# Two GNN layers on one core: the running states of the first layer's scan kept in two PSUM banks

## The chip, the cores and the metric

One Trainium2 chip, one of its cores. The metric is the device time of one launch in microseconds (us); lower is better. Engines are named as in the profile: PE is TensorE (PEld its weight loads), DVE is VectorE, ACT is ScalarE, POOL is GpSimd, SP is SyncE.

## The reference

A graph has 6250 nodes with 256 features and 200000 edges, sorted by destination. Two layers run one after the other, each behind a layer norm and a relu and with a residual sum:

```
h = relu(layernorm(x))
theta = (h[dst] - h[src]) @ theta_w.T + theta_b
e = relu(theta + h[src] @ phi_w.T + phi_b)
x = x + segment_max(e, dst)                          # layer 0

h = relu(layernorm(x))
aggr = segment_sum(edge_weight * h[src'], dst') + (1 + eps) * h
h2 = relu(relu(aggr @ W1 + b1) @ W2 + b2)
x = x + normalise(h2) * scale + offset               # layer 1
```

Layer 1 reads the edges the other way round (its rows are `src`, its columns `dst`), so its edge list has to be sorted by `src` first.

## The kernel before

**Tables.** A prologue turns x into a table of 6272 rows (`table_b`) with what an edge's source contributes. After it come two edge loops of the same build, one for each layer, with a node stage behind each.

**The edge loop of layer 0.** The 200000 edges lie in 128 partitions of 1563 consecutive edges (CP = 1563). Column k is the k-th edge of each partition. For each column POOL issues an indirect DMA that gathers 128 rows of `table_b` into a ring of 16 slots, `gring` (L489), in batches of four columns; batch n waits until DVE has folded the last column of batch n-4 (semaphore `folded`). DVE folds each column (L1192): state(k) = max(state(k-1) + keep0, row), with keep0 zero inside a run of one destination and hugely negative at its start. The states lie in `sring`, a ring of 16 columns in SBUF, and SP stores them in batches of four to DRAM (L407), from where the node stage later reads the last one of each node. 49 of the 1563 columns ("raw" columns, `RAW`) are not gathered from the table; their rows are gathered from x ahead and computed on PE, ACT and DVE by the side jobs below. So there are 1514 gathers.

**What runs beside the folds.** Layer 1's list is sorted during layer 0's edge loop, by a bitonic network of 193 units. Eight columns belong to one unit: columns 8 to 15 to unit 0, and so on; within a unit the text calls them p0 to p7. A sorting unit is, on DVE, one instruction behind each of the folds p2 to p6: swap mask (L1138), upper keys (L1143), lower keys (L1147), upper values (L1153) and lower values (L1157). On ACT it is a copy of half the keys to PSUM, `partner` (L596, needed by the instruction of p2, waits for the lower keys of the unit before), and a copy of all values (L600, needed at p5, waits for the lower values of the unit before). 22 of the 193 units are "turn" units: PE transposes keys and values (L841), ACT copies the result back (L608), and DVE only folds.

**The side jobs.** Three units make one round i, for i = 0 to 48 (`divmod(u, 3)`, parts 0, 1, 2). In a round, one raw block is normalised, transposed (`turn_job`) and multiplied by a weight (`product_job`), and so is one block of nodes; a copy (`copy_job`, L615) lies between transpose and product, and an evacuation (`evac_job`, L619) behind the product. In part 2, four pieces of `find_piece` and `count_piece` follow: PE multiplies a one-hot matrix with 512 columns of the edge list into a PSUM bank (L798; the fourth piece has 28 columns), and ACT reads it with Sign and an accumulator (L578) to count, for a block of 128 nodes, where each node's last edge is. The order of each engine's instructions is written out by hand in one loop over units for ACT, one for PE, and one over columns for DVE. All run in that order, and wait on semaphores.

**PSUM.** Eight banks: `side_tp`, `found0`, `found1`, `partner` (2), `swap` (2), `side_mm`. In layer 0 the find pieces alternate between `found0` and `found1`, so PE computes one while ACT counts the other; the jobs' transposes go to `side_tp`, their products to `side_mm`:

```
                elif q >= 2:
                    pe.wait_ge(counted[l], q - 1)
                bank = found1 if l else found[q % 2]
```

Layer 1's edge loop gathers from `table_hw` (L533); ACT weights each row into PSUM (L704) and DVE folds it with a state in `sring` (L1283).

## Time and profile before

| what | us |
|---|---|
| median of 3 runs | 4117.47 |
| lowest and highest | 4114.88, 4119.32 |
| the profiled execution, its own time | 4115.26 |
| span of its trace | 4113.2 |
| POOL busy | 3067.1 (75%) |
| DVE busy | 3029.1 (74%) |
| ACT busy | 1665.5 (40%) |
| PE busy | 2107.2 (51%) |

Of the span, layer 0's gathers take the stretch from 85.6 to 2017.7 us. The busy shares are means over the whole span and say nothing of the order in which engines wait for each other; the chain of waits, the source view of one line and a timeline of some microseconds do. Busy time of POOL is time in gather instructions; a pause of 0.30 us stands before each of them.

### The profile page before, as it was taken

The page shows a single profiled execution, that of the slowest core. Times are in us where ns is not written, and L with a number is a line of the kernel's source. Part 1 is how long each engine was busy: PE and PEld are TensorE (multiplying, and loading weights), DVE is VectorE, ACT ScalarE, POOL GpSimd, SP SyncE. Part 2 cuts the span into 40 slices and gives each one's busy share as a digit, 9 for nine tenths or more (in the row PEclk, how much of TensorE's full clock was granted, in tenths as well). Part 3 has the DMA queues.
Part 4 walks back from the last instruction along what each step waited for, and adds up shares of the span by engine and source line. Part 5 has one row for each costly group of instructions (what it writes and reads, how often), then busy time and mean ns, then how long its engine had stood idle before and what let it go on. Part 6 is the DMA issues. An engine that isn't in the chain of part 4 may idle for free.

```text
span 4113.2 us, 33790 instructions
## 1 busy us (share of the span) xinstructions
PE 2107.2 (51%) x7827; PEld 1501.3 (36%) x7827; DVE 3029.1 (74%) x5840; ACT 1665.5 (40%) x3657; POOL 3067.1 (75%) x3204
## 2 busy tenths in 40 slices
PE   5335444444444441000178888888888888820006
PEld 4112222222222220000056666666666666610004
DVE  5998888888888887777676676666666667654437
ACT  4344444444444442222254444444444443433335
POOL 6777777777777777777667777777777777777775
PEclk8556566656666665555599999999999999965558
DMA  8666666666666666666556666666666666666664
GB/s 255 204 209 211 210 211 210 211 211 211 212 208 216 206 219 205 205 206 209 193 191 212 213 213 217 213 217 208 217 213 217 213 216 210 216 214 210 209 211 148
DMA packets 302981, 863.61 MB, mean 210 GB/s; under 512 B 65430, under 2 KB 100413, under 8 KB 302781
## 3 DMA queue, kind: packets, MB, share of 16 engines
q0 software_dynamic: 153024, 418.61, 34.6%
q1 hardware_dynamic: 145981, 439.54, 29.3%
q10 hardware_dynamic: 3776, 3.31, 0.2%
q8 instruction: 63, 1.03, 0.1%
q14 instruction: 137, 1.12, 0.1%
HBM read 430.25 MB, written 430.94 MB: 209 GB/s over the span
## 4 chain that ended last, share of the span: by engine, by line
POOL 47%; issue 27%; DVE 13%; DMA 9%; PE 3%; ACT 1%; SPq 0%; DVEq 0%; POOLq 0%; ACTq 0%
POOL gring L533 31%; POOL gring L489 16%; DMA gring<-table_b,src_i 6%; DVE sring L1192 5%; DVE valbuf L1153 2%; DVE valbuf L1157 1%; PE partner L753 1%; DVE swap L1138 1%; DMA gring<-table_hw,keybuf 1%; DVE bn L959 1%; PE found L798 1%; DMA table_b<-rows_n 1%; DVE x_sb L1246 0%; DVE sring L1240 0%; PE side_mm L753 0%
## 5 line engine op out<-in xcount | busy, mean ns | idle before, releaser
L489 POOL DMA_INDIRECT gring<-table_b,src_i x1514 | 1470.9, 972 | 466.4 <-issue 425.2
L533 POOL DMA_INDIRECT gring<-table_hw,keybuf x1515 | 1436.3, 948 | 480.9 <-issue 456.0
L1192 DVE SCALAR_TENSOR_TENSOR sring<-sring,keep,gring 128x256 f32<-128x256 f32 x1514 | 724.2, 478 | 296.9 <-DMA gring<-table_b,src_i 272.9
L903 PE MATMUL side_tp<-a_sb,src_i 128*128 128x256 f32 x2352 | 633.7, 392 | 162.0 <-DVE src_i L1312 161.7
L1283 DVE SCALAR_TENSOR_TENSOR sring<-sring,valbuf,swap 128x256 f32<-128x256 f32 x781 | 375.5, 481 | 352.9 <-issue 222.5
L903 PE MATMUL partner<-a_sb,src_i 128*128 128x256 f32 x2352 | 610.6, 382 | 0.0
L903 PEld LDWEIGHTS side_tp<-a_sb,src_i 128*128 128x128 f32 x2352 | 437.5, 193 | 338.6 <-DVE src_i L1312 271.7
L704 ACT ACTIVATE swap<-gring,valbuf 128x256 f32<-128x256 f32 x781 | 326.1, 464 | 553.5 <-DMA gring<-table_hw,keybuf 553.5
L903 PEld LDWEIGHTS partner<-a_sb,src_i 128*128 128x128 f32 x2352 | 452.1, 192 | 63.1
L1283 DVE SCALAR_TENSOR_TENSOR sring<-sring,valbuf,partner 128x256 f32<-128x256 f32 x392 | 188.2, 480 | 314.7 <-issue 172.0
L798 PE MATMUL found<-listf,pick 128*128 128x512 f32 (+1 forms) x784 | 380.1, 594 | 72.0 <-DVE pick L1028 55.5
L1312 DVE TENSOR_SCALAR src_i<-found,node_half 128x512 f32<-128x512 f32 x588 | 411.2, 744 | 3.1 <-PE found L894 3.0
L600 ACT ACTIVATE valbuf<-valbuf 128x1664 f32<-128x1664 f32 x171 | 271.7, 1589 | 313.2 <-DVE valbuf L1157 313.0
L704 ACT ACTIVATE partner<-gring,valbuf 128x256 f32<-128x256 f32 x368 | 160.6, 468 | 537.1 <-DMA gring<-table_hw,keybuf 537.1
L596 ACT ACTIVATE partner<-keybuf 128x832 f32<-128x832 f32 (+3 forms) x173 | 148.5, 859 | 503.9 <-DVE keybuf L1147 420.1
L748 PE MATMUL found<-ident,sring 128*128 128x128 f32 x298 | 51.7, 298 | 504.4 <-DVE sring L1283 360.5
L578 ACT ACTIVATE found<-found,node_half 128x512 f32<-128x512 f32 (+1 forms) x392 | 214.4, 547 | 207.4 <-PE found L798 204.0
L753 PE MATMUL side_mm<-wb_t,hst 128*128 128x256 f32 x196 | 96.9, 646 | 344.5 <-ACT hst L615 344.5
L841 PE MATMUL partner<-ident,keybuf 128*128 128x128 f32 x286 | 66.2, 406 | 365.8 <-DVE keybuf L1147 363.9
L798 PEld LDWEIGHTS found<-listf,pick 128*128 128x128 f32 x784 | 159.7, 224 | 232.8 <-ACT found L578 101.9
L748 PEld LDWEIGHTS found<-ident,sring 128*128 128x128 f32 x298 | 36.4, 150 | 525.0 <-DVE sring L1283 360.6
L1153 DVE COPY_PREDICATED valbuf<-swap,valbuf 128x832 f32<-128x832 int32 (+3 forms) x173 | 226.2, 1309 | 0.0
(185 smaller groups left out, 3132.0 us busy)
## 6 DMA issues: line engine op xcount, KB each, us to landing
states<-sring SPq DMA_DIRECT2D x780, 512.0 KB, 3.0
gring<-table_hw,keybuf POOLq DMA_INDIRECT x1515, 3.1
gring<-table_b,src_i POOLq DMA_INDIRECT x1514, 2.9
table_b<-rows_n SPq DMA_DIRECT2D x24, 256.0 KB, 4.9
table_hw<-a_sb SPq DMA_DIRECT2D x24, 256.0 KB, 2.4
out_x<-sring SPq DMA_DIRECT2D x24, 256.0 KB, 2.1
x_sb<-in_x SPq DMA_DIRECT2D x6, 896.0 KB, 14.2
gring<-states,last_i POOLq DMA_INDIRECT x98, 3.1
```

Of the source, the lines that this page charges most:

```text
L489: pool.indirect_dma_start(gring[:, SLOT_OF[k], :], None, table_b, bass.IndirectOffsetOnAxis(ap=src_i[:, k:k + 1], axis=0)).then_inc(gather ...
L533: pool.indirect_dma_start(gring[:, k % SPAN, :], None, table_hw, bass.IndirectOffsetOnAxis(ap=idx1[:, k:k + 1], axis=0)).then_inc(gathered ...
L578: last = act.activation(piece, piece, ACT.Sign, bias=node_half[:, t:t + 1], scale=-1.0, accum_out=signs[:, t, m:m + 1])
L596: last = act.activation(scratch(partner, at, width, length), hi, ACT.Copy)
L600: act.activation(moved[:, :], vals[:, :], ACT.Copy).then_inc(vals_copied, 1)
L704: last = act.activation(weighted_row(n, s), row, ACT.Copy, scale=weight[:, k:k + 1])
L798: pe.matmul(bank[:, 0:w], pick[:, t % 2, :], listf[:, lo:lo + w], start=True, stop=True)\
L903: last = pe.matmul(picked_row(s), onehot[(NB * r + t) % 3][:, s * P:(s + 1) * P], a_sb[:, t, :], start=(t == 0 and s % 2 == 0), stop=(t == ...
L1153: last = dve.copy_predicated(m_hi, scratch(swap_i, at, width, length), v_lo)
L1192: dve.scalar_tensor_tensor(sring[:, k % SPAN, :], sring[:, (k - 1) % SPAN, :], keep0[:, k:k + 1], row, ALU.add, ALU.max).then_inc(folded[0 ...
L1283: dve.scalar_tensor_tensor(sring[:, k % SPAN, :], sring[:, (k - 1) % SPAN, :], keep1[:, k:k + 1], weighted_row(n, s), ALU.mult, ALU.add)\
L1312: dve.tensor_scalar(onehot[q % 3], spread_ps[:, 0:512], node_half[:, t:t + 1], None, ALU.is_equal)\
```

## The change

In layer 0 the states no longer lie in the SBUF ring. They live in two PSUM banks, `found0` and `side_tp`, two columns in each, so four states in all. DVE's fold reads one state from PSUM and writes the next there. ACT copies each pair of columns (128x512) to `sring` (`states_upto`), from where SP stores it as before. Pair (k, k+1) is copied after fold k+2, and DVE may fold column k+4 only after that copy. These copies are placed in ACT's hand-written order: `states_upto(c)` copies every pair whose second column is below c. DVE's wait for the stores goes to ACT.

Since two banks are taken, find and count pieces of layer 0 use `found1` alone, so that piece q is computed after piece q-1 is counted. The jobs' transposes go to the second half of `side_mm`, the bank of their products, so that a transpose waits for the evacuation of the last product: `turn_job(2i)` moves from part 1 to part 2, and `turn_job(2i+1)` from part 2 to part 0 of the next round.

```diff
--- before.py
+++ after.py
@@ -240,6 +240,13 @@
+        state_ps = [found0, side_tp]
+        side_turn = side_mm[:, D:2 * D]
+
+        def state(k):
+            return state_ps[k // 2 % 2][:, k % 2 * D:(k % 2 + 1) * D]
+
...
                 r = n % SLOTS
-                sp.wait_ge(folded[l], BATCHES[n][-1] + 1)
+                if l == 0:
+                    sp.wait_ge(states_copied, BATCHES[n][-1] // 2 + 1)
+                else:
+                    sp.wait_ge(folded[l], BATCHES[n][-1] + 1)
                 sp.dma_start(edge_rows[l][:, BATCHES[n][0]:BATCHES[n][-1] + 1, :],
                              sring[:, BATCHES[n][0] % SPAN:BATCHES[n][-1] % SPAN + 1, :]).then_inc(stored[l][r], 16)
...
@@ -573,7 +584,7 @@
                 q = 4 * t + m
                 act.wait_ge(row_found[l], q + 1)
                 w = PIECE if m < 3 else LAST_PIECE
-                bank = found1 if l else found[q % 2]
+                bank = found1
...
@@ -581,9 +592,24 @@
                     last = act.activation(after_row[:, t:t + 1], bank[:, w:w + 1], ACT.Copy)
                 last.then_inc(counted[l], 1)
 
-            def sort_stage(unit):
+            pairs_done = [0]
+
+            def states_upto(c):
+
+                while 2 * pairs_done[0] + 2 <= c and 2 * pairs_done[0] < CP:
+                    k = 2 * pairs_done[0]
+                    n, some = OWNER[k], min(2, CP - k)
+                    act.wait_ge(folded[0], min(k + 3, CP))
+                    if k == BATCHES[n][0] and n >= SLOTS:
+                        act.wait_ge(stored[0][n % SLOTS], states_stored(n - SLOTS))
+                    act.activation(flat(sring[:, k % SPAN:k % SPAN + some, :]), state_ps[k // 2 % 2][:, 0:some * D], ACT.Copy)\
+                        .then_inc(states_copied, 1)
+                    pairs_done[0] += 1
+
+            def sort_stage(unit, base):
                 n, turns = unit.stage, unit.turns
                 keys, vals, moved = keybuf[unit.keys], valbuf[unit.vals], valbuf[1 - unit.vals]
+                states_upto(base if unit.flips else base - 4)
...
                     last = act.activation(scratch(partner, at, width, length), hi, ACT.Copy)
                 last.then_inc(partner_copied, 1)
+                states_upto(base - 2)
                 if n:
                     act.wait_ge(vals_sorted, n)
                 act.activation(moved[:, :], vals[:, :], ACT.Copy).then_inc(vals_copied, 1)
...
+            def sort_turn(unit, base):
                 for m in range(8):
+                    states_upto(base - 4 + m)
                     target = (keybuf[1 - unit.keys] if m < 4 else valbuf[1 - unit.vals])
...
-                act.activation(hst[:, 1, :], side_tp[:, 0:D], ACT.Copy).then_inc(s_copied, 1)
+                act.activation(hst[:, 1, :], side_turn, ACT.Copy).then_inc(s_copied, 1)
...
                 i, part = divmod(u, 3)
                 if i < NB and part == 0:
+                    states_upto(base + 1)
                     act.wait_ge(raw_stat, 2 * i + 2)
                     act.activation(raw_std[:, :], raw_mv[:, 1:2], ACT.Sqrt, bias=ln_eps[:, 0:1]).then_inc(raw_root, 1)
                 if 0 < i <= NB and part == 0:
                     evac_job(2 * (i - 1), a_sb[:, i - 1, :])
+                    states_upto(base + 3)
                     copy_job(2 * i - 1)
                 if i < NB and part == 1:
+                    states_upto(base + 1)
...
                 if i < NB and part == 2:
+                    states_upto(base + 1)
                     copy_job(2 * i)
                     act.wait_ge(s_turned, 2 * i + 1)
                     normal(hst[:, 0, :], i).then_inc(s_norm, 1)
                     for m in range(4):
+                        states_upto(base + 2 + m)
                         count_piece(0, i, m)
+            states_upto(CP + 2)
...
                     pe.wait_ge(picked[l], t + 1)
-                if l and q:
+                if q:
                     pe.wait_ge(counted[l], q)
-                elif q >= 2:
-                    pe.wait_ge(counted[l], q - 1)
                 lo = 1 + m * PIECE
                 w = PIECE if m < 3 else LAST_PIECE + 1
-                bank = found1 if l else found[q % 2]
+                bank = found1
...
             def turn_job(q):
                 pe.wait_ge(s_norm, q + 1)
-                if q:
-                    pe.wait_ge(s_copied, q)
-                turn(side_tp, hst[:, 0, :]).then_inc(s_turned, 1)
-
-            def product_job(q, i):
-
-                pe.wait_ge(s_copied, q + 1)
                 if q == 0:
                     pe.wait_ge(gate_made[0], 1)
                 else:
                     pe.wait_ge(s_evac, q)
+                turn(side_turn, hst[:, 0, :]).then_inc(s_turned, 1)
+
...
-                if i < NB and part == 1:
+                if i < NB and part == 2:
                     turn_job(2 * i)
-                if i < NB and part == 2:
                     product_job(2 * i, i)
-                    turn_job(2 * i + 1)
                 if 0 < i <= NB and part == 0:
+                    turn_job(2 * i - 1)
                     product_job(2 * i - 1, i - 1)
...
+                if l == 0:
+                    pe.wait_ge(states_copied, -(-CP // 2))
+                else:
+                    pe.wait_ge(folded[l], CP)
...
-            chain(dve.memset(sring[:, SPAN - 1, :], 0.0))
+            chain(dve.memset(state(3), 0.0))
...
-                n = OWNER[k]
-                if k == BATCHES[n][0] and n >= SLOTS:
-                    dve.wait_ge(stored[0][n % SLOTS], states_stored(n - SLOTS))
+                if k % 2 == 0 and k >= 4:
+                    dve.wait_ge(states_copied, k // 2 - 1)
                 if k in RAW:
...
-                dve.scalar_tensor_tensor(sring[:, k % SPAN, :], sring[:, (k - 1) % SPAN, :],
-                                         keep0[:, k:k + 1], row, ALU.add, ALU.max).then_inc(folded[0], 1)
+                dve.scalar_tensor_tensor(state(k), state(k + 3), keep0[:, k:k + 1], row, ALU.add, ALU.max)\
+                    .then_inc(folded[0], 1)
```

**ACT, a round's part 2 (layer 0).** Before, from `evac_job` on, the first row behind the unit's copy of values; L619 is `evac_job`, L615 `copy_job`, L578 the counts, L596 and L600 the copies of the next sorting unit:

```order
L619 ACTIVATE a_sb<-side_mm 128x256 [waits side_product,l0_folded]
L615 ACTIVATE hst<-side_tp 128x256 [waits side_product,side_turned]
L548 ACTIVATE hst<-x_sb,ln 128x256 [waits side_turned]
L578 ACTIVATE found,signs<-found,node_half 128x512 [waits l0_row_found] x3
L578 ACTIVATE found,signs<-found,node_half 128x27 [waits l0_row_found]
L581 ACTIVATE after_row<-found 128x1
L596 ACTIVATE partner<-keybuf 128x832 [waits turn_copied,keys_flipped,keys_sorted]
L600 ACTIVATE valbuf<-valbuf 128x1664 [waits vals_sorted]
L631 ACTIVATE raw_std<-raw_mv,ln_eps 128x1 [waits raw_stat]
L619 ACTIVATE a_sb<-side_mm 128x256 [waits side_product]
```

And now, where L605 is the copy of a pair of states, L647 `evac_job`, L643 `copy_job`, L589 the counts, L622 the next unit's copy of keys and L627 the copy of values:

```order
L647 ACTIVATE a_sb<-side_mm 128x256 [waits side_product,l0_folded]
L605 ACTIVATE sring<-side_tp 128x512 [waits l0_folded]
L643 ACTIVATE hst<-side_mm 128x256 [waits side_product,side_turned]
L559 ACTIVATE hst<-x_sb,ln 128x256 [waits side_turned]
L605 ACTIVATE sring<-found 128x512 [waits l0_stored2,l0_folded]
L589 ACTIVATE found,signs<-found,node_half 128x512 [waits l0_row_found] x2
L605 ACTIVATE sring<-side_tp 128x512 [waits l0_folded]
L589 ACTIVATE found,signs<-found,node_half 128x512 [waits l0_row_found]
L589 ACTIVATE found,signs<-found,node_half 128x27 [waits l0_row_found]
L592 ACTIVATE after_row<-found 128x1
L622 ACTIVATE partner<-keybuf 128x832 [waits turn_copied,keys_flipped,keys_sorted]
L605 ACTIVATE sring<-found 128x512 [waits l0_stored3,l0_folded]
L627 ACTIVATE valbuf<-valbuf 128x1664 [waits vals_sorted]
L605 ACTIVATE sring<-side_tp 128x512 [waits l0_folded]
```

Four copies of states came in, one of them between the second and third count, one between the next unit's copy of keys and its copy of values.

**PE, part 2 and the next part 0.** Before (L748 `turn_job`, L753 `product_job`, L798 `find_piece`):

```order
L753 MATMUL side_mm<-wb_t,hst 128x256 [waits side_evac,side_copied]
L753 MATMUL side_mm<-wb_t,hst 128x256
L748 MATMUL side_tp<-ident,hst 128x128 [waits side_copied,side_norm]
L748 MATMUL side_tp<-ident,hst 128x128
L798 MATMUL found<-listf,pick 128x512 [waits l0_counted,l0_picked]
L798 MATMUL found<-listf,pick 128x512 [waits l0_counted] x2
L798 MATMUL found<-listf,pick 128x28 [waits l0_counted]
L753 MATMUL side_mm<-wa_t,hst 128x256 [waits side_evac,side_copied]
L753 MATMUL side_mm<-wa_t,hst 128x256
L824 MATMUL side_mm<-bias_a,ones 128x256
L825 MATMUL side_mm<-bias_a,ones 128x256
L748 MATMUL side_tp<-ident,hst 128x128 [waits side_copied,side_norm]
L748 MATMUL side_tp<-ident,hst 128x128
```

And now (L783 `turn_job`, L788 `product_job`, L831 `find_piece`):

```order
L783 MATMUL side_mm<-ident,hst 128x128 [waits side_evac,side_norm]
L783 MATMUL side_mm<-ident,hst 128x128
L788 MATMUL side_mm<-wb_t,hst 128x256 [waits side_copied]
L788 MATMUL side_mm<-wb_t,hst 128x256
L831 MATMUL found<-listf,pick 128x512 [waits l0_counted,l0_picked]
L831 MATMUL found<-listf,pick 128x512 [waits l0_counted] x2
L831 MATMUL found<-listf,pick 128x28 [waits l0_counted]
L783 MATMUL side_mm<-ident,hst 128x128 [waits side_evac,side_norm]
L783 MATMUL side_mm<-ident,hst 128x128
L788 MATMUL side_mm<-wa_t,hst 128x256 [waits side_copied]
L788 MATMUL side_mm<-wa_t,hst 128x256
L855 MATMUL side_mm<-bias_a,ones 128x256
L856 MATMUL side_mm<-bias_a,ones 128x256
```

Each transpose now stands directly ahead of its own product, and waits for the evacuation; the find pieces are in one place as before.

## Rows read from the trace of the kernel before

**Rows 1.** The page, part 4: the chain that ended last, by engine and line.

```profile
POOL 47%; issue 27%; DVE 13%; DMA 9%; PE 3%; ACT 1%; SPq 0%; DVEq 0%; POOLq 0%; ACTq 0%
POOL gring L533 31%; POOL gring L489 16%; DMA gring<-table_b,src_i 6%; DVE sring L1192 5%; DVE valbuf L1153 2%; DVE valbuf L1157 1%; PE partner L753 1%; DVE swap L1138 1%; DMA gring<-table_hw,keybuf 1%; DVE bn L959 1%; PE found L798 1%; DMA table_b<-rows_n 1%; DVE x_sb L1246 0%; DVE sring L1240 0%; PE side_mm L753 0%
```
**Rows 2.** The page, part 5: gathers and folds of both layers.

```profile
L489 POOL DMA_INDIRECT gring<-table_b,src_i x1514 | 1470.9, 972 | 466.4 <-issue 425.2
L533 POOL DMA_INDIRECT gring<-table_hw,keybuf x1515 | 1436.3, 948 | 480.9 <-issue 456.0
...
L1192 DVE SCALAR_TENSOR_TENSOR sring<-sring,keep,gring 128x256 f32<-128x256 f32 x1514 | 724.2, 478 | 296.9 <-DMA gring<-table_b,src_i 272.9
L1283 DVE SCALAR_TENSOR_TENSOR sring<-sring,valbuf,swap 128x256 f32<-128x256 f32 x781 | 375.5, 481 | 352.9 <-issue 222.5
```
**Rows 3.** The source view of L489: what ended its idle time (us, times).

```profile
  issue: 425.2, 1395
  DVE sring L1192: 36.0, 118
```
**Rows 4.** Timeline: start, duration, instruction; DVE beside two long gathers.

```profile
1005.53 0.48 DVE L1192 SCALAR_TENSOR_TENSOR sring<-sring,keep,gring 128x256 f32<-128x256 f32 x1
1005.69 1.14 POOL L489 DMA_INDIRECT gring<-table_b,src_i  x1 [0.30 <-issue]
...
716.81 0.57 DVE L1122 TENSOR_SCALAR keybuf<-keybuf 128x784 f32<-128x784 f32 x1
716.89 1.29 POOL L489 DMA_INDIRECT gring<-table_b,src_i  x1 [0.30 <-issue]
```
**Rows 5.** Windows: length, busy (count) of PE, PEld, DVE, ACT, POOL; L1192; L489.

```profile
107.10:1544.00 1436.90, 625.90 (x1636) 358.25 (x1636) 1232.71 (x2135) 619.27 (x1183) 1093.07 (x1129) 0.62 0.64 211
1544.00:2017.70 473.70, 29.92 (x116) 22.48 (x116) 371.73 (x603) 117.47 (x121) 360.61 (x372) 0.51 0.62 206
...
107.10:1544.00 1436.90, 561.65 (x1177) 0.62 0.64 211
...
107.10:1544.00 1436.90, 1093.07 (x1129) 0.62 0.64 211
```
**Rows 6.** Timeline of ACT and PE in the third unit of one side job.

```profile
1006.93 1.59 ACT L600 ACTIVATE valbuf<-valbuf 128x1664 f32<-128x1664 f32 x1 [1.91 <-DVE valbuf L1157]
...
1008.43 0.37 ACT L619 ACTIVATE a_sb<-side_mm 128x256 f32<-128x256 f32 x1
1008.70 0.38 ACT L615 ACTIVATE hst<-side_tp 128x256 f32<-128x256 f32 x1
...
1009.12 2.07 PE L753 MATMUL side_mm<-wb_t,hst 128*128 128x256 f32 x4 [7.88 <-ACT hst L615]
...
1010.99 0.63 PE L748 MATMUL side_tp<-ident,hst 128*128 128x128 f32 x2
...
1011.42 4.69 PE L798 MATMUL found<-listf,pick 128*128 128x512 f32 x8
...
1013.37 0.66 ACT L578 ACTIVATE found<-found,node_half 128x512 f32<-128x512 f32 x1 [3.81 <-PE found L798]
...
1013.95 0.19 ACT L578 ACTIVATION_READ_ACCUMULATOR found<-found,node_half 128x1 f32 x1
...
1014.88 0.66 ACT L578 ACTIVATE found<-found,node_half 128x512 f32<-128x512 f32 x1 [0.73 <-PE found L798]
...
1015.74 0.66 ACT L578 ACTIVATE found<-found,node_half 128x512 f32<-128x512 f32 x1
...
1016.41 0.25 ACT L578 ACTIVATE found<-found,node_half 128x27 f32<-128x27 f32 x1
...
1016.72 0.89 ACT L596 ACTIVATE partner<-keybuf 128x784 f32<-128x784 f32 x1
```
**Rows 7.** Groups by form between 200 and 1500 us.

```profile
L798 PE MATMUL found<-listf,pick 128*128 128x512 f32 x264 | 172.0, 788 | 0.2
...
L608 ACT ACTIVATE keybuf<-partner 128x512 f32<-128x512 f32 x51 | 30.2, 600 | 78.9 <-PE partner L841 78.9
```

More of the change, by code:

```diff
@@ L271, in two_gnn_layers @@
         cols_ready = [sem(f"l{l}_cols_ready") for l in range(2)]
+        states_copied = sem("states_copied")
         keys_built, keys_flipped, partner_copied = sem("keys_built"), sem("keys_flipped"), sem("partner_copied")
@@ L600, in sort_stage @@
                 act.activation(moved[:, :], vals[:, :], ACT.Copy).then_inc(vals_copied, 1)
-            def sort_turn(unit):
+            def sort_turn(unit, base):
                 for m in range(8):
+                    states_upto(base - 4 + m)
                     target = (keybuf[1 - unit.keys] if m < 4 else valbuf[1 - unit.vals])
@@ L623, in _ @@
             for u, unit in enumerate(UNITS):
+                base = LEAD + PIECES * u
                 if unit.kind == "turn":
-                    sort_turn(unit)
+                    sort_turn(unit, base)
                 else:
-                    sort_stage(unit)
+                    sort_stage(unit, base)
                 i, part = divmod(u, 3)
                 if i < NB and part == 0:
+                    states_upto(base + 1)
                     act.wait_ge(raw_stat, 2 * i + 2)
@@ L803, in shift_counts @@
                 pe.wait_ge(cum_made[l], 1)
-                pe.matmul(found[0][:, 0:NB], below[:, :], cum[:, 1:NB + 1], start=True, stop=False)
-                pe.matmul(found[0][:, 0:NB], wrap[:, :], cum[:, 0:NB], start=False, stop=True).then_inc(cum_shifted[l], 1)
+                pe.matmul(found1[:, 0:NB], below[:, :], cum[:, 1:NB + 1], start=True, stop=False)
+                pe.matmul(found1[:, 0:NB], wrap[:, :], cum[:, 0:NB], start=False, stop=True).then_inc(cum_shifted[l], 1)
             def turn_job(q):
                 pe.wait_ge(s_norm, q + 1)
-                if q:
-                    pe.wait_ge(s_copied, q)
-                turn(side_tp, hst[:, 0, :]).then_inc(s_turned, 1)
-            def product_job(q, i):
-                pe.wait_ge(s_copied, q + 1)
                 if q == 0:
@@ L819, in product_job @@
                     pe.wait_ge(s_evac, q)
+                turn(side_turn, hst[:, 0, :]).then_inc(s_turned, 1)
+            def product_job(q, i):
+                pe.wait_ge(s_copied, q + 1)
                 if q % 2 == 0:
@@ L858, in spread_carry @@
             def spread_carry(l):
-                pe.wait_ge(folded[l], CP)
+                if l == 0:
+                    pe.wait_ge(states_copied, -(-CP // 2))
+                else:
+                    pe.wait_ge(folded[l], CP)
                 turn(tp[0], tail_row).then_inc(tail_turned[l], 1)
@@ L1041, in last_edges @@
                 dve.wait_ge(cum_shifted[l], 1)
-                dve.tensor_tensor(has[:, l, :], cum[:, 1:NB + 1], found[0][:, 0:NB], ALU.is_gt)
+                dve.tensor_tensor(has[:, l, :], cum[:, 1:NB + 1], found1[:, 0:NB], ALU.is_gt)
                 chain(dve.tensor_scalar(last_f[:, :], cum[:, 1:NB + 1], -1.0 - spare, None, ALU.add))
```

## The prediction, made before the run

> **What bounds the kernel now.** I read the page's chain first: POOL holds 47% of the chain and "issue" 27%, and the two gather lines lead it [rows 1]. "Issue" is the pause ahead of each gather. The reader is to see that the gathers' number and pace set both edge loops. The groups give the pace [rows 2]: layer 0's gather takes 972 ns on average, layer 1's 948, and 0.305 us of pause comes to each, so 1.277 us a gather in layer 0. The source view says whether POOL ever waits for DVE [rows 3]: every pause, the 118 that end with a fold too, is 0.3 us (36.0/118), the usual one. So POOL never waits for a fold in layer 0, while DVE waits 272.9 us for gathered rows [rows 2]. DVE is the follower, with slack.
>
> How much slack decides this change. The windows [rows 5] show the side jobs' stretch, 107.1 to 1544 us: 49 rounds of three units (24 columns, 23 gathers) in 1436.9 us, 29.3 us a round. DVE is busy 1232.7/49 = 25.2 us of it. So 4.1 us a round is what new waits of DVE may cost before POOL is held up. Behind 1544 us DVE is busy 78% and has more.
>
> **What the change does to POOL.** The timeline [rows 4] shows why layer 0's gathers are the longer ones: a fold is in flight when a gather starts (1005.53 to 1006.01, the gather from 1005.69), and the gather takes 1.14 instead of 0.95 us. Layer 1's fold has one input in PSUM, and its gathers take 948 ns. The new fold of layer 0 has its state in PSUM too. If all excess went, it would be 1514 x 24 ns = 36 us; other instructions, as the one beside the gather at 716.89, lengthen gathers too and stay, so I take 30 us, between 0 and 36. The Trainium skill, "SBUF — State Buffer", section "Who interferes with whom", has a DVE instruction with two SBUF inputs contend with a GpSimd instruction that reads SBUF, and one with a single SBUF input not. By that rule the sum would be a plain gain, which is a rival below; the trace's 972 against 948 agrees with it.
>
> **What it does to ACT and DVE.** A copy of 128x512 from PSUM takes ACT 0.60 us (row of L608, [rows 7]); 782 pairs are 469 us more work, on an engine that is busy 43% in the side jobs' stretch [rows 5]. In sum that fits. A fold with PSUM operands: layer 1's takes 481 ns against 478 [rows 2]; nearest row, so nothing, with 0.05 us either way as bounds. What matters is order. DVE may not fold column k+4 before pair k, k+1 is copied, and ACT does that copy only where it stands in its list. Where ACT has a long wait ahead of it, DVE stops.
>
> **The round's loop.** I follow one round from V, the start of the values' copy in part 2, by the rows of one such unit [rows 6].
> - V to `evac_job` 1.50, its length 0.37. The transpose, which now waits for it, takes some 0.6: 2.5. `copy_job` 0.38, and the product starts 0.05 behind it and takes 2.07: 5.0. (Before, the copy stood at 1.77; the product ended at 4.3.)
> - First find piece: 1.75 from the end of what was ahead of it on PE to ACT's count (1011.62 to 1013.37): 6.8.
> - Before, pieces overlapped with counts and followed each other by 1.51 and 0.86. Now piece, count and piece take turns. One round of that is a piece (two matmuls, 0.79 us on average each [rows 7], so 1.6; 1.7 and 0.86 as bounds) and the count with its accumulator read, 0.78: 2.4. The third count starts at 11.6 and ends at 12.3. The short fourth piece takes 0.5, its reads 0.43: 13.3.
> - The key copy of the next unit, 0.9, and only then `states_upto` copies pair (p4, p5), 0.6: 14.8. DVE's fold p0 of the next unit needs that pair. By its own work DVE would be there at about 8.4, a third of its 25.2.
>
> So from V to p0 it takes 14.8 us, in a range of 13.3 (later pieces at the fast 0.86) to 15.3; I take 14.6. From that p0 DVE does part 0 and part 1, two thirds of a round's 25.2 us: 16.8. At p2 of each unit it waits on: the pair (p6, p7) is free to copy after p0 but lies behind the values' copy (1.5), and comes about 0.75 and 0.35 us late in the two units: 1.1. Then ACT starts the next V. The loop is closed, 14.6 + 16.8 + 1.1 = 32.5 us a round. Each link is a wait or an engine's order, so no buffer shortens it. Turn units shift work inside it (ACT's eight copies have state copies between them), and I set them at nothing, with 1 us a round as bound.
>
> POOL alone would take 23 x 1.253 = 28.8 us. So the loop decides, by 3.7 us a round. POOL's lead hides the start: gather batch n needs a fold two batches behind DVE's present place, some 8 us, used up once.
>
> **Sum** against the profiled execution, 4115.3 us:
> - 49 rounds at 32.5 instead of 29.3: +155
> - the lead of POOL that is used up: -8
> - 385 gathers outside the stretch, each up to 24 ns shorter: -6 (0 to -9)
> - tail: the last pair is copied behind the last fold before the carry can start: +1
> - other moves: `turn_job(2i+1)` and its product go to part 0, where ACT copies pairs between them; their result is needed two units later, so nothing, and up to 0.5 us a round if ACT waits for them. The store now waits for the copy, and is read back 16 columns later: nothing. DVE's wait for stores goes, which ended no idle time that the rows show.
>
> That is 4257; the execution lay 2 us below the median of the runs, so 4259 as a median. With the ends of the loop (31.0 to 34.5 us) it is 4185 to 4355.
>
> **Rivals.**
> 1. *The states' waits are covered, and the shorter gathers are the whole effect.* The loop must be under 28.8 us a round, so V to p0 below 11. For it: ACT has 57% idle, and much of its work can run while DVE waits for gathered rows. Against: the chain of product, three alternations and two copies has no idle time in it that could be taken. Time: 4117 - 30 = 4087. Chance 0.13.
> 2. *A draw.* The loop costs what the gathers win, which needs 29.1 to 29.7 us a round, so pieces at the fast rate and no wait at p2: 4109 to 4125. Chance 0.03.
> 3. *A milder loop.* Pieces at the fast clock once PE has run for a while (the third piece came 0.86 behind the second) and DVE's waits at p2 covered: 30 to 31 us a round, 4117 + 49 x 1.2 - 12 = 4160. It belongs to the slower side. Chance 0.17.
> 4. *More than the loop.* Sorting units without jobs stop too (a values' copy ahead of each pair) and folds in PSUM take 0.05 to 0.1 us more on 17 folds of the loop, 35 us a round: from 4360 on. Chance 0.07.
> The forecast has 0.60: 4190 to 4340.
>
> **How the numbers follow.** A measurement here tells apart about 0.2%, 8 us. Faster: 0.13. Same: 0.03. Slower: 0.84. The predicted time is the forecast's own, 4258. The range leaves out rival 1, 2 and part of 4: 4140 to 4345.
>
> **What would show it.** In the trace after: DVE's folds in the side jobs' stretch wait for ACT's pair copies, most of all in fold p6 of part 2 and p0 of the next unit, 4 us or more a round. POOL's gathers then have pauses over 0.3 us ended by DVE folds, from about 150 us on and ending near 1700, and the stretch of 49 rounds takes some 1590 us. PE's find matmuls are preceded by waits for the count. Gathers in layer 0 average 950 ns, whatever the time does; from 1.7 ms on they follow each other by 1.253 us. Layer 1 is as before. I am wrong if a round takes under 29 us: then ACT reached the pair copies in time, and the step on alternating pieces or on the two thirds failed. If gathers still average 970, the fold was not what lengthened them.

## The result, and the profile after

| | us |
|---|---|
| before, median of 4 runs | 4118.4 (4114.9 to 4120.1) |
| the change, median of 4 runs | 4313.2 (4306.9 to 4321.1) |
| ratio | 1.0476 (1.0463 to 1.049) |
| profiled execution after, its span | 4306.9, 4304.8 |

The change makes the kernel 195 us slower, 4.8%. The prediction said 4258 in a range of 4140 to 4345.

The page of the kernel after, parts 1, 4 and 5, answers to [rows 1, 2]:

```profile
PE 2199.4 (51%) x7827; PEld 1512.8 (35%) x7827; DVE 3037.9 (71%) x5840; ACT 2098.6 (49%) x4439; POOL 3035.0 (71%) x3204
...
POOL 35%; issue 28%; DVE 12%; ACT 11%; PE 11%; DMA 3%; DVEq 0%; ACTq 0%; SPq 0%; POOLq 0%
POOL gring L544 30%; PE found L831 6%; POOL gring L500 5%; DVE found L1224 3%; ACT found L589 3%; DVE side_tp L1224 3%; ACT valbuf L627 3%; ACT sring L605 2%; PE side_mm L788 2%; DVE valbuf L1190 2%; DVE swap L1171 2%; PE partner L788 1%; ACT partner L622 1%; PE side_mm L783 1%; DMA gring<-table_hw,keybuf 1%
...
L500 POOL DMA_INDIRECT gring<-table_b,src_i x1514 | 1439.2, 951 | 686.2 <-issue 435.9
L544 POOL DMA_INDIRECT gring<-table_hw,keybuf x1515 | 1437.0, 949 | 481.9 <-issue 458.5
```

Two things happened at once. Layer 0's gathers (L500) became as short as layer 1's: 951 ns instead of 972. And POOL now sits idle for 686 us ahead of them instead of 466. Its line fell from 16% of the chain to 5%, and in its place stand PE's find pieces, ACT's counts, ACT's copies and DVE's folds, the members of the prediction's loop.

The source view of the fold (L1224) says who waits:

```profile
  ACT sring L605: 395.4, 258
  DMA gring<-table_b,src_i: 72.4, 69
...
  ACT sring L605: 479.1, 332
  POOL gring L500: 245.4, 163
```

The first two rows are what DVE's folds wait for, the other two who waits for a fold. DVE's wait for gathered rows fell from 273 to 72 us, and 395 us of waiting for ACT's pair copies came instead. POOL, which never waited for more than its usual pause [rows 3], now stands idle 1.5 us on average ahead of 163 gathers that a fold released, 245 us in all.

The windows answer to [rows 5]; the last row counts the folds (L1224) of the first window:

```profile
107.50:1746.50 1639.00, 709.46 (x1634) 364.57 (x1634) 1240.02 (x2134) 944.69 (x1772) 1076.76 (x1137) 0.57 0.57 185
1746.50:2206.50 460.00, 31.60 (x118) 23.39 (x118) 372.94 (x603) 222.55 (x307) 345.21 (x364) 0.50 0.65 210
...
107.50:1746.50 1639.00, 575.64 (x1176) 0.57 0.57 185
```

The 49 rounds with side jobs (1176 folds) take 1639 us, 33.45 a round instead of 29.3. DVE's work in them is nearly what it was, 1240 us against 1233. All of the loss lies here: 1639 - 1437 = +202. Behind it 14.2 us come back (from the end of the rounds to the start of the last fold it takes 463.1 us, before 477.3), and 4 us are spread over the rest: +192, the difference of the spans.

One part 2, of the slower kind (timeline; start, duration, instruction), beside [rows 6]:

```profile
1037.15 1.59 ACT L627 ACTIVATE valbuf<-valbuf 128x1664 f32<-128x1664 f32 x1 [0.38 <-DVE valbuf L1190]
...
1038.65 0.37 ACT L647 ACTIVATE a_sb<-side_mm 128x256 f32<-128x256 f32 x1
...
1039.16 0.66 PE L783 MATMUL side_mm<-ident,hst 128*128 128x128 f32 x2 [11.97 <-ACT a_sb L647]
...
1039.85 0.38 ACT L643 ACTIVATE hst<-side_mm 128x256 f32<-128x256 f32 x1 [0.35 <-PE side_mm L783]
...
1040.29 2.07 PE L788 MATMUL side_mm<-wb_t,hst 128*128 128x256 f32 x4 [0.47 <-ACT hst L643]
...
1044.11 0.66 ACT L589 ACTIVATE found<-found,node_half 128x512 f32<-128x512 f32 x1 [2.90 <-PE found L831]
...
1044.94 2.07 PE L831 MATMUL found<-listf,pick 128*128 128x512 f32 x2 [0.87 <-ACT found L589]
...
1047.05 0.66 ACT L589 ACTIVATE found<-found,node_half 128x512 f32<-128x512 f32 x1 [2.16 <-PE found L831]
...
1047.72 0.59 ACT L605 ACTIVATE sring<-side_tp 128x512 f32<-128x512 f32 x1
...
1048.35 0.49 DVE L1224 SCALAR_TENSOR_TENSOR side_tp<-found,keep,gring 128x256 f32<-128x256 f32 x1 [3.42 <-ACT sring L605]
1049.62 0.94 POOL L500 DMA_INDIRECT gring<-table_b,src_i  x1 [2.98 <-DVE side_tp L1224]
...
1049.99 0.66 ACT L589 ACTIVATE found<-found,node_half 128x512 f32<-128x512 f32 x1 [1.68 <-PE found L831]
...
1051.82 0.87 ACT L622 ACTIVATE partner<-keybuf 128x832 f32<-128x832 f32 x1
1052.60 0.60 ACT L605 ACTIVATE sring<-found 128x512 f32<-128x512 f32 x1
1053.08 1.60 ACT L627 ACTIVATE valbuf<-valbuf 128x1664 f32<-128x1664 f32 x1
1053.23 0.49 DVE L1224 SCALAR_TENSOR_TENSOR found<-side_tp,keep,gring 128x256 f32<-128x256 f32 x1 [3.07 <-ACT sring L605]
```

Read it as a relay. ACT's values' copy starts at 1037.15 (V); the product runs from V+3.1, the first count from V+7.0; then PE and ACT take turns, 2.94 us a piece. Fold p6 waits 3.42 us for the pair copy between the second and third count, and POOL's next gather waits 2.98 us behind that fold. Fold p0 of the next unit waits 3.07 us for the pair behind the key copy and starts at V+16.1.

### The profile page after: what moved, and what is told of

It is laid out like the page before. It is cut to its first block, busy times and chain, and to the rows that moved or that the text cites. A ratio compares the mean times of both kernels' runs of the same rounds, so it can differ in the third digit from the quotient of the medians.

```text
span 4304.8 us, 35141 instructions
## 1 busy us (share of the span) xinstructions
PE 2199.4 (51%) x7827; PEld 1512.8 (35%) x7827; DVE 3037.9 (71%) x5840; ACT 2098.6 (49%) x4439; POOL 3035.0 (71%) x3204
## 4 chain that ended last, share of the span: by engine, by line
POOL 35%; issue 28%; DVE 12%; ACT 11%; PE 11%; DMA 3%; DVEq 0%; ACTq 0%; SPq 0%; POOLq 0%
POOL gring L544 30%; PE found L831 6%; POOL gring L500 5%; DVE found L1224 3%; ACT found L589 3%; DVE side_tp L1224 3%; ACT valbuf L627 3%; ACT sring L605 2%; PE side_mm L788 2%; DVE valbuf L1190 2%; DVE swap L1171 2%; PE partner L788 1%; ACT partner L622 1%; PE side_mm L783 1%; DMA gring<-table_hw,keybuf 1%
## 5 line engine op out<-in xcount | busy, mean ns | idle before, releaser
L500 POOL DMA_INDIRECT gring<-table_b,src_i x1514 | 1439.2, 951 | 686.2 <-issue 435.9
L831 PE MATMUL found<-listf,pick 128*128 128x512 f32 (+1 forms) x784 | 440.3, 649 | 202.1 <-ACT found L589 145.1
L783 PE MATMUL side_mm<-ident,hst 128*128 128x128 f32 x196 | 63.9, 429 | 654.4 <-ACT a_sb L647 637.3
L589 ACT ACTIVATE found<-found,node_half 128x512 f32<-128x512 f32 (+1 forms) x392 | 215.1, 549 | 311.7 <-PE found L831 311.6
L605 ACT ACTIVATE sring<-side_tp 128x512 f32<-128x512 f32 x391 | 231.6, 592 | 264.0 <-DVE found L1224 263.7
L1224 DVE SCALAR_TENSOR_TENSOR side_tp<-found,keep,gring 128x256 f32<-128x256 f32 x342 | 168.6, 493 | 250.8 <-ACT sring L605 244.2
L605 ACT ACTIVATE sring<-found 128x512 f32<-128x512 f32 x391 | 232.9, 596 | 222.6 <-DVE side_tp L1224 215.4
L831 PEld LDWEIGHTS found<-listf,pick 128*128 128x128 f32 x784 | 162.5, 231 | 434.4 <-ACT found L589 342.2
L783 PE MATMUL found<-ident,sring 128*128 128x128 f32 x298 | 52.7, 303 | 502.8 <-DVE sring L1315 360.8
L627 ACT ACTIVATE valbuf<-valbuf 128x1664 f32<-128x1664 f32 x171 | 271.8, 1590 | 54.0 <-DVE valbuf L1190 53.7
L1224 DVE SCALAR_TENSOR_TENSOR found<-side_tp,keep,gring 128x256 f32<-128x256 f32 x391 | 191.0, 488 | 147.1 <-ACT sring L605 135.7
```

Source lines behind the costliest of these rows:

```text
L500: pool.indirect_dma_start(gring[:, SLOT_OF[k], :], None, table_b, bass.IndirectOffsetOnAxis(ap=src_i[:, k:k + 1], axis=0)).then_inc(gather ...
L589: last = act.activation(piece, piece, ACT.Sign, bias=node_half[:, t:t + 1], scale=-1.0, accum_out=signs[:, t, m:m + 1])
L605: act.activation(flat(sring[:, k % SPAN:k % SPAN + some, :]), state_ps[k // 2 % 2][:, 0:some * D], ACT.Copy)\
L627: act.activation(moved[:, :], vals[:, :], ACT.Copy).then_inc(vals_copied, 1)
L783: last = pe.transpose(bank_ap[:, k * P:(k + 1) * P], rows[:, k * P:(k + 1) * P], ident[:, :])
L831: pe.matmul(bank[:, 0:w], pick[:, t % 2, :], listf[:, lo:lo + w], start=True, stop=True)\
```

## The experiments

All times are medians. Each ratio is to runs of the kernel before that were made beside the kernel in question (their medians lie between 4109 and 4118 us), so ratios compare kernels better than times do.

| run | us | ratio to before | us a round |
|---|---|---|---|
| the change | 4313.2 | 1.0476 | 33.45 |
| no counts | 4079.4 | 0.9916 (0.990 to 0.9933) | 28.80 |
| before, no counts | 4114.0 | 1.0003 (0.9994 to 1.0013) | 29.37 |
| one bank only | 4144.8 | 1.0072 (1.0055 to 1.0089) | 30.13 |
| pair first | 4304.1 | 1.0468 (1.0449 to 1.0487) | 33.50 |
| both pairs earlier | 4288.9 | 1.0446 (1.0428 to 1.0463) | 33.21 |
| earlier, behind part 2 only | 4266.5 | 1.0368 (1.0351 to 1.0386) | 32.67 |
| one piece less | 4191.1 | 1.0204 (1.0187 to 1.0221) | 31.16 |
| spread | 4124.1 | 1.0025 (1.0015 to 1.0035) | 29.79 |
| spread and ordered | 4085.5 | 0.9934 (0.992 to 0.9947) | 28.83 |

A round is a 49th of the time from the fold of column 8 to that of column 1184, in each run's trace (29.32 us in the kernel before). The diffs are cut to the lines that carry the idea; three dots stand for what is left out.

**No counts.** The loop without its longest link. Layer 0's last edges are then not made from counts, so its result is in part another.

```diff
                     for m in range(4):
                         states_upto(base + 2 + m)
-                        count_piece(0, i, m)
...
-                    for m in range(4):
-                        find_piece(0, i, m)
```

> The changed kernel without the find and count pieces of layer 0 (the node's last edge is then not computed; each node reads some other edge's row, so part of layer 0's result is another). Theory, the round's loop: without the three alternations of piece and count, the chain from the values' copy to fold p0 falls from 14.6 us to DVE's own 9 to 10, a round to DVE's 25.2 us of work and about 3 us of waits, so POOL bounds again at 28.8 us: 4085 to 4120 us, gathers of 950 ns and almost no pause of POOL ended by a fold. Rival, the handshake itself (every pair copy in every unit is late, whatever ACT does besides): at least two thirds of the loss stays, 4240 or more.

4079.4 us; a round is 28.80, POOL's own 23 x 1.253. The rest of the change, with all its pair copies, does not hold POOL up here, and the kernel is faster than the one before by 0.84%. The idle time of its gathers (source view of L500) is again nothing but pauses, 40.6 us in 132 of them ended by a fold being 0.31 us each:

```profile
L500 POOL DMA_INDIRECT gring<-table_b,src_i x1514: 940/946/2432, 86.0 to 1983.3; - x190
its engine sat idle before it (us, times) until:
  issue: 420.7, 1381
  DVE found L1218: 26.8, 88
  DVE side_tp L1218: 13.8, 44
```

**Before, no counts.** The control, with the same work left out.

```diff
-                    for m in range(4):
-                        count_piece(0, i, m)
```

> The kernel before without the find and count pieces of layer 0 (the same work left out as in the changed kernel without them). Theory: POOL bounds the kernel before and never waits, so leaving work of PE and ACT out changes nothing: 4105 to 4120 us, gathers of 970 ns. Then the 34 us that the changed kernel without counts wins belong to the states in PSUM. Rival, the missing pieces are themselves worth time: 4080 or so, gathers of 950 ns or pauses shorter.

4114.0 against 4113.8: no difference. So the missing pieces are worth nothing by themselves in a kernel that POOL bounds, and the 34 us belong to the states in PSUM.

**One bank only.** The side part of the change on the kernel before: pieces in one bank, and the jobs' transposes in the products' bank and moved as in the change. The states stay in the ring.

```diff
-                bank = found1 if l else found[q % 2]
+                bank = found1
...
-                turn(side_tp, hst[:, 0, :]).then_inc(s_turned, 1)
+                turn(side_turn, hst[:, 0, :]).then_inc(s_turned, 1)
```

> The kernel before with only the side part of the change: find and count pieces in one bank, the jobs' transposes in the products' bank and moved as in the change, states still in the SBUF ring. Theory: pieces and counts take turns and the key copy of the next unit ends about 14.2 us after V, but DVE needs it only at p2, two columns later, and has a ring of 16 states: a round is 29 to 30 us, 4115 to 4160 us, gathers still 970 ns. Rival, the alternation alone costs the loss whatever the states do: 4280 or more. Rival, it costs nothing: 4113 to 4121.

4144.8, +31 us, in the expected range. Taking turns, with the jobs moved, costs a sixth of the loss. The rest needs the short window of states as well: with 16 states DVE goes on folding while ACT waits for PE. Its fold p0 starts 6.4 us behind part 2's `evac_job`, against 13.2 us in the change, on average over the rounds.

**One piece less.** A dose of the same cause: the second of the three long pieces is left out, and the last edges with it.

```diff
-                        count_piece(0, i, m)
+                        if m != 1:
+                            count_piece(0, i, m)
...
-                    for m in range(4):
+                    for m in (0, 2, 3):
                         find_piece(0, i, m)
```

> The changed kernel without the second long find and count piece of each round (and without the last edges made from the counts, so that layer 0's result is in part another). Theory: the round's loop is a sum, so a piece less takes its own 2.0 or 2.9 us off each of 49 rounds: 98 to 142 us less than the changed kernel, 4165 to 4215. Rival, DVE is bound by something beside the counts in most rounds: less than 50 us less.

4191.1, 122 us less than the change, in the expected range. 2.3 us a round of it (33.45 to 31.16, 112 us) lie in the rounds, where a piece and its count take 2.4 us on average. The loop is a sum: what leaves ACT's chain in part 2 leaves the round.

**Pair first.** In the unit behind a part 2, the pair (p4, p5) ahead of the key copy.

```diff
-                states_upto(base if unit.flips else base - 4)
+                states_upto(base if unit.flips else base - 2 if behind else base - 4)
```

(`behind` is true for part 0 units behind a part 2.)

> The changed kernel, with the copy of pair (p4, p5) ahead of the next unit's key copy, in the units that follow a part 2. Theory: fold p0 waits for that pair at the end of the loop's chain, so the key copy's 0.8 us leaves the loop, except in the rounds where the following unit has flips or is a turn: 0.8 x 40 = 32 us less, 4270 to 4285. Rival, that DVE is held elsewhere (its copies of values in every unit): within 8 us of the changed kernel, 4305 to 4320.

4304, ratio 1.0468 against 1.0476, within both intervals: nothing won. My expectation fell; the timeline of this run says why:

```profile
1054.24 0.60 ACT L606 ACTIVATE sring<-found 128x512 f32<-128x512 f32 x1
1054.72 0.88 ACT L623 ACTIVATE partner<-keybuf 128x832 f32<-128x832 f32 x1
1054.87 0.49 DVE L1226 SCALAR_TENSOR_TENSOR found<-side_tp,keep,gring 128x256 f32<-128x256 f32 x1 [2.28 <-ACT sring L606]
...
1055.50 1.60 ACT L628 ACTIVATE valbuf<-valbuf 128x1664 f32<-128x1664 f32 x1
...
1056.98 0.60 ACT L606 ACTIVATE sring<-side_tp 128x512 f32<-128x512 f32 x1
...
1057.62 0.49 DVE L1226 SCALAR_TENSOR_TENSOR side_tp<-found,keep,gring 128x256 f32<-128x256 f32 x1 [1.46 <-ACT sring L606]
```

Fold p0 (1054.87) is earlier, but p2 (1057.62) waits 1.46 us for the pair (p6, p7), which is copied behind the values' copy. In the change that wait is 0.68 us, in a round of the same kind:

```profile
1055.20 0.49 DVE L1224 SCALAR_TENSOR_TENSOR side_tp<-found,keep,gring 128x256 f32<-128x256 f32 x1 [0.68 <-ACT sring L605]
```

Over the rounds p0 comes 0.6 us sooner, p2 at the same time (15.1 us behind `evac_job` in both). So the link that closes the loop is p2, and the path to it is all that ACT does from the counts to that pair. Changing places within it wins nothing.

**Both pairs earlier.** So, with the first move kept, the pair (p6, p7) ahead of the values' copy, in all sorting units.

```diff
                 last.then_inc(partner_copied, 1)
-                states_upto(base - 2)
+                states_upto(base)
```

> The changed kernel with find and count pieces where the change has them, and two pair copies earlier in ACT's order: (p4, p5) ahead of the key copy behind a part 2, and (p6, p7) ahead of the values' copy in every sorting unit. Theory: the run with the first move alone won nothing because DVE is released by the pair behind the values' copy, at p2, and the copies ahead of it on ACT only changed places. Moved ahead of the values' copy, that pair comes about 1.5 us earlier, behind each part 2 and some 0.4 us in the other units: 1.5 to 2.5 us a round, 4190 to 4240. Rival, the counts' chain alone holds DVE: as the run with one move, 4295 to 4315.

4288.9, ratio 1.0446: some 12 us won by the ratios, 24 by the medians, where 70 or more were expected; the measured time lies in neither of the two expected ranges. p2 did come 1.2 us earlier (13.9 instead of 15.1), but from p2 to the next `evac_job` of part 2 it takes 19.2 instead of 18.3 us. By ACT's order the values' copy now stands behind a pair that waits for fold p0, in part 2 too, where it starts the next turn of the loop; the next run tests that.

**Earlier, behind part 2 only.**

```diff
-                states_upto(base)
+                states_upto(base if behind else base - 2)
```

> As the run with both moves, but pair (p6, p7) goes ahead of the values' copy only in the unit behind a part 2, not in part 1 and part 2. Theory: with both moves everywhere, the values' copy of part 2, where the next turn of the loop starts, waited for fold p0, and gave back what p2 had won. Now only the gain is left, some 1.3 to 1.5 us in each round whose next unit sorts: 4235 to 4260. Rival, DVE is held by something else at p2: 4285 or more.

4266.5, ratio 1.0368, a round 32.67: the p2 to `evac_job` stretch is back at 18.5, and p2 stays early (14.1). The direction and the place hold. The size does not: 0.8 us a round instead of 1.3 to 1.5, and the time is 6 us over the range. Of the 0.8, p2 gives 1.0 and the stretch behind it takes 0.2 back; why p2 gains no more than 1.0 stays open.

**Spread.** All work done, but never waited for: a long piece is computed at the end of a PE unit and counted by ACT in the next unit. The last edges are taken three units later.

```diff
+                if 0 < i <= NB:
+                    states_upto(base + 1)
+                    count_piece(0, i - 1, part)
+                    if part == 2:
+                        count_piece(0, i - 1, 3)
...
+                if 0 < i <= NB and part == 2:
+                    find_piece(0, i - 1, 3)
...
+                if i < NB and part == 2:
+                    find_piece(0, i, 0)
+                if 0 < i <= NB and part < 2:
+                    find_piece(0, i - 1, part + 1)
```

> The changed kernel, with all its work, but find and count pieces spread over the units: one piece is computed by PE at the end of a unit and counted by ACT in the next one, behind the values' copy; the short fourth piece follows the third. Theory: ACT then waits for PE for about 0.6 us a round instead of 6, DVE's own work of 25.2 us and 2 to 3.5 us of waits make the round, near POOL's 28.8: 4085 to 4150. Rival, ACT simply has too much work in these units: it does the same work here, so 4280 or more.

4124.1: 189 us of the loss are gone with the same work on every engine (ACT busy 2089.9 us against 2098.6). ACT's load was not the matter; the waiting inside its list was. Nor was PE's speed by itself: in the rounds the 512-column find matmuls take 1087 ns on average here and 894 in the change, so the faster kernel has the slower ones.

**Spread and ordered.** With the pair copies moved as well. Here the counts are no longer in the loop, so a values' copy that waits for fold p0 harms nothing.

```diff
-                states_upto(base - 2)
+                states_upto(base)
...
+                    if part == 2:
+                        states_upto(base + 2)
                     count_piece(0, i - 1, part)
...
-                    states_upto(base + 1)
+                    states_upto(base + 4)
                     copy_job(2 * i)
```

(and `base - 2` behind a part 2, as in the run with the pair first)

> The spread version with ACT's pair copies put where DVE asks for them: ahead of the values' copy in each sorting unit, ahead of the counts and of the jobs' copy in part 2, ahead of the key copy behind a part 2. All work is done. Theory: what was left of the loss in the spread version (4124) was DVE waiting for pair (p0, p1) behind two counts and for (p6, p7) behind the values' copy, 2.5 us a round; without it POOL bounds throughout at 1.253 us a gather: 4078 to 4095 us, faster than both kernels. Rival, ACT's order is not the matter but its sum of work: 4115 to 4130 again.

4085.5, 0.66% faster than the kernel before (0.992 to 0.9947) and 5.3% faster than the change. Its windows:

```profile
106.00:1520.00 1414.00, 736.80 (x1624) 367.81 (x1624) 1243.60 (x2141) 922.64 (x1760) 1069.53 (x1130) 0.56 0.66 214
1520.00:1986.00 466.00, 37.73 (x130) 25.16 (x130) 375.40 (x607) 226.00 (x320) 351.89 (x373) 0.51 0.66 212
```

POOL gathers at the same pace in both, 1130 in 1414 us: 1.251 us each.

**Two SBUF inputs, and one.** What lengthens a gather: four more additions of 128x256 per unit on DVE, from unit 155 on, in the kernel without counts. Each was run once (4081.5 and 4084.4 us); what counts here are the gathers in their traces.

```diff
+                    if u >= 3 * NB + 8 and piece in (0, 1, 2, 7):
...
+                        dve.tensor_tensor(flat(pick[:, :, :]), x_sb[:, 0, :], x_sb[:, 1, :], ALU.add).then_inc(dve_chain, 1)
```

> The changed kernel without find and count pieces, with four more DVE additions of 128x256 in each unit from unit 155 on, both inputs in SBUF (their result is used by nothing). Theory, a DVE instruction with two SBUF inputs that is in flight when a gather starts lengthens it by the rest of its own time: gathers in the stretch of these units go from 949 to 957 to 967 ns on average. Rival, only the fold's own tile or its writes did it: 947 to 952.

And with `found1[:, 0:D]`, a PSUM bank, in place of the second input:

> The same, with the additions' second input in a PSUM bank, so one SBUF input. Theory: gathers stay at 947 to 952 ns in that stretch, with DVE as busy as in the run beside it. Rival, any DVE work lengthens gathers: as long as there.

The averages in the stretch, 1640 to 2000 us, are 953 and 949 ns, with 946 without additions. The second is as expected, the first less (957 to 967), since few additions meet the start of a gather, and one odd gather (1357 and 1433 ns) in each run makes up part of it. The gathers that do meet one are clear. Two SBUF inputs:

```profile
1700.62 0.41 DVE L1227 TENSOR_TENSOR pick<-x_sb 128x256 f32<-128x256 f32 x1
1700.72 1.13 POOL L500 DMA_INDIRECT gring<-table_b,src_i  x1 [0.31 <-issue]
```

One:

```profile
1689.54 0.41 DVE L1227 TENSOR_TENSOR pick<-x_sb,found 128x256 f32<-128x256 f32 x1
1689.65 0.95 POOL L500 DMA_INDIRECT gring<-table_b,src_i  x1 [0.30 <-issue]
```

Of the gathers that start with 0.2 to 0.4 us of such an addition left, the 12 with two SBUF inputs take 1.10 us on average, the 8 with one 0.947. The folds tell the same in larger numbers: with 0.2 to 0.3 us of a fold left, a gather takes 1.046 us in the kernel before (109 of them) and 0.948 in the one after (114).

## Why the prediction was right, and where it missed

**The bound and the gathers.** POOL's pace was the bound, and its gathers fell from 972 to 951 ns, as said (950). The step that gave 30 us for it is measured by the run without counts against its control: 34 us. The Trainium skill, "SBUF — State Buffer", section "Who interferes with whom", names the contention of a DVE instruction with two SBUF inputs with a GpSimd instruction that reads SBUF; the two runs with additions bear it out in this kernel, 1.10 against 0.947 us a gather. That gain alone is not what the change gives, since POOL no longer sets the pace.

**The loop.** V to fold p0 was put at 14.6 us (product ended at 5.0, first count at 6.8). Measured over 47 rounds, with V taken 1.5 us ahead of `evac_job`: first count at 6.74, p0 at 14.64. The pieces came in kinds: from count to count it is 2.94 us twice in 17 of 48 rounds, and in the others 2.0 first and 2.0 to 2.9 next, where 2.4 was taken. The mean is 2.4. The row at 1044.94 above shows two find matmuls in 2.07 us; in another round they take 1.12:

```profile
1015.27 1.12 PE L831 MATMUL found<-listf,pick 128*128 128x512 f32 x2 [0.87 <-ACT found L589]
```

That the mean came out is partly luck. A piece was priced as two matmuls of 0.79 us; they took 0.89 each, but overlap by some 0.2, so that a piece came to 1.5 us where 1.6 was put.

**The step that missed: turn units.** They were "set at nothing, with 1 us a round as bound". A round measured 33.45 us instead of 32.5, 47 us over all and just inside that bound. From fold to fold, the 31 rounds without a turn unit take 32.5 us, as forecast; the 18 with one take 31.0 (turn in part 0, 3 rounds), 34.4 (part 1, 6) and 36.9 us (part 2, 9), while in the kernel before they were the shorter ones, 28.1 to 28.8 against 29.8. Set against DVE's own work from p0 to the next V, the excess is about 1 us without a turn unit, where the prediction had 1.1, and about 3, 4.5 and 4 us with one, some 50 us in all beyond the 1.1.

For a turn in part 2 the timeline shows the link that was left out. The values go through PE before ACT comes to `evac_job` (L647):

```profile
561.43 1.97 PE L872 MATMUL swap<-ident,valbuf 128*128 128x128 f32 x8 [1.14 <-DVE valbuf L1190]
...
562.38 0.60 ACT L605 ACTIVATE sring<-side_tp 128x512 f32<-128x512 f32 x1 [1.51 <-DVE found L1224]
...
562.87 1.16 ACT L636 ACTIVATE valbuf<-swap 128x512 f32<-128x512 f32 x2
...
563.61 1.25 PE L872 MATMUL swap<-ident,valbuf 128*128 128x128 f32 x5 [0.21 <-ACT valbuf L636]
563.93 0.59 ACT L605 ACTIVATE sring<-found 128x512 f32<-128x512 f32 x1
...
564.73 0.77 ACT L636 ACTIVATE valbuf<-swap 128x512 f32<-128x512 f32 x2 [0.21 <-PE swap L872]
...
565.38 0.39 ACT L647 ACTIVATE a_sb<-side_mm 128x256 f32<-128x256 f32 x1
```

In those nine rounds `evac_job` starts 3.9 us behind the end of DVE's lower values, in rounds without a turn unit 1.5 us. That is 2.4 of the 2.8 us of excess, and it stood in the trace of the kernel before too (3.5 against 1.5), where nothing waited for it. For turns in parts 0 and 1 the link was not followed. That the turn units carry the excess is read from the traces; no run took it out by itself. But the run without counts has them all, and its rounds with a turn in part 2 take 29.5 us: they cost only as a link of the loop.

**What closes the loop.** The prediction had p0 as the gate and added a wait at p2. The sum was nearly right, the reading of it not: the run with the pair first moved p0 and left the time alone, since p2 waits for the whole of ACT's list up to the pair (p6, p7).

**The other terms.** The used-up lead and the shorter gathers behind the stretch were put at -14 together; measured -14.2. The fold in PSUM takes 490 ns on average in the rounds instead of 477, within the 0.05 us allowed. The rival of a covered handshake is what the run "spread and ordered" reaches, 4085 against 4087 as priced; it needed another order of ACT's work. The rival of values' copies that hold up every sorting unit is out: the units without jobs lie behind 1746 us, where POOL keeps its pace (364 gathers in 460 us, 1.26 each).

## What to carry to other kernels

In this kernel a shorter ring between two engines was paid for by the longest stretch of waits of the engine that drains it. Its total load says little: here ACT was 57% idle in the stretch before, and had the time. Before a ring is cut, follow one full turn of the drainer's list, with what it waits for in its place, and compare it with the pace of the bound. If it is longer, move the waited-for work by one unit, so that it is ready when its turn comes. And when an in-order list closes a loop, exchanging two of its entries ahead of the gate wins nothing.

## What the runs showed of the hardware

- A gather that starts with 0.2 to 0.4 us left of a DVE fold with two SBUF inputs takes 1.09 us on average instead of 0.95 (171 gathers of the kernel before), and ends 0.82 us behind the fold's end, within some 0.01 us. With 0.05 to 0.13 us left it takes 0.947 (72 gathers). With one of the inputs in PSUM it is not lengthened: 0.948 (246 gathers of the kernel after). Over 1514 gathers this was worth 34 us.
- Two tensor inputs are not the only case. The `TENSOR_SCALAR` of the keys [rows 4], with one tensor as input and output in SBUF, lengthens gathers too: eight of them in the kernel before end 0.81 us behind it.
- The same two 512-column matmuls took 2.07 us in some rounds and 1.12 in others. The granted clock from 1044.9 to 1047.1 us is 0.50, the lower level (1.2 GHz), and from 1015.2 to 1016.5 us 1.00, the higher (2.4 GHz). PE had stood idle for 12 us ahead of part 2's transposes in rounds of either kind. The loop made PE's time at the lower level part of the kernel's time, 0.94 us a piece.
